# Attention scores from scaled 16-bit parts instead of fp32r, and part of the last exponentials rounded on VectorE

## The chip, the cores and the metric

The kernel runs on the 8 cores of one Trainium2 chip. Every core runs the same program on its own 256 rows of the output; nothing is exchanged between cores. The metric is device time in microseconds (us) of the slowest core. Before the change the median of 3 runs is 234.73 us (234.72 to 234.93). TensorE is called PE, VectorE DVE, ScalarE ACT, GpSimd POOL and SyncE SP, as in the profile.

## The reference

One macaron block on 2048 rows of 128 numbers: a gated feed-forward part, attention with 16 heads of 64, and the same feed-forward part again.

```
x = z
x = x + 0.5 * ffn(layernorm(x), w_gate, w_up, w_down)     # silu(x wg) * (x wu), then wd; int weights / 127
q = layernorm(x) @ wq @ fcq_w + fcq_b ; k, v likewise     # 16 heads of 64
x = x + (softmax(q k^T / 8) v) @ fco_w + fco_b
x = x + 0.5 * ffn(layernorm(x), w_gate, w_up, w_down)
```

All is fp32 in the reference.

## The kernel before

Every core computes the first feed-forward part and the keys and values for all 2048 rows, and queries for its own 256 rows. The factors of the heads are folded into the queries, so that all heads share one set of keys (64 numbers per row) and one of values.

**The head** (0 to about 60 us) does the layer norms, the first feed-forward part in 12 steps "H0 0" to "H0 11" (four groups of 512 rows, three chunks of the hidden size), its down projections "D0 0" to "D0 3", transposes of the normalised rows ("T0", "T1"), keys "K", values "V", queries "qp" and products of weights ("MH", "fqT", "fkT", "wvT", "wvS"). The order of these steps is written by hand, one list for each engine (TENSOR_BEFORE, SCALAR_BEFORE, VECTOR_BEFORE, POOL_BEFORE); each engine goes through its list strictly in that order. The steps that need a PSUM bank take four banks in turn, in the order of PE's list (FILLS, bank_and_use): the fifth step waits until the first one's bank has been read and given back. The names gen_full0 to 3 and gen_free0 to 3 in the rows of order below are the semaphores of these banks. A hidden step H0 k waits on PE for ACT and DVE to have emptied the two banks of step k - 2.

**The loop** goes over 64 steps. A block is a pair of heads: 2 heads times 256 queries are 512 columns, and there are 8 blocks of 8 steps. A step t takes 256 keys:

- scores(t) on PE: four matmuls of 512 columns, two for each 128 keys. Precision comes from splitting: KK holds each key's rounded part in partitions 0 to 63 and what rounding left in 64 to 127, QQ the rounded queries twice, QL what rounding left of the queries and, in two more rows, minus the shift (the maximum of a row), which K1 multiplies by 1.0. KK, QQ, QL and K1 are fp32r.
- ACT computes the exponential of the step's two banks twice: rounded to fp16 into Ph (a ring of 6 steps, line 702), and in fp32 into Pf (2 steps; the profile calls it work, line 712).
- POOL subtracts them: Pl = Pf - Ph in fp16 (line 540). From step 52 on (SHARED) POOL does one half and DVE the other (line 953). Pf(t + 2) on ACT waits for both to be done with Pf(t).
- products_hi(t) on PE multiplies the values by Ph, two matmuls; products_lo_and_sums(t) multiplies them by Pl and adds up the columns, 16 small matmuls that run four at a time side by side.

Beside that, PE computes each row's maximum ahead of time, 16 score tiles ("M", line 1048) for each block, two of them in each round as a pair of half-height matmuls (line 1056), and DVE takes the maximum of each tile (line 833). When a block's maxima are there, DVE makes the shift in six small stages, and SP moves it into QL by DMA. At a block's end ACT and DVE copy the sums out (lines 723, 959), SP moves them by DMA, and PE and DVE multiply and add the block's output ("out", lines 1262 and 914).

PE's order in the loop is written for rounds of four steps (DOUBLE_CYCLES): scores(t), M, scores(t+1), products_hi(t-2), M, products_hi(t-1), M, scores(t+2), M, products_hi(t), [out], scores(t+3), products_hi(t+1), pair, four times products_lo_and_sums (t-2 to t+1), pair. Every second round has the out job. scores(t+2) waits until Pf(t) is done and its two banks are free. From scores(58) on the order is written out by hand.

**The tail** is the end of the last block, the second feed-forward part and the store, from about 218 us on.

Of the kernel before, what the change touches and what calls it, by code (L numbers as in the profile page):

```python
# [77 lines left out]
def maxima(block, first, last):  # L78
# [154 lines left out]

def build(nc, z, wq, wk, wv, fcq_w, fcq_b, fck_w, fck_b, fcv_w, fcv_b, fco_w, fco_b, w_gate, w_up, w_down,
          out):
    ctx = ExitStack()
    with ctx:
# [1169 lines left out]
```

## Time and profile before

| | |
|---|---|
| median of the runs | 234.73 us |
| the profiled execution | 235.57 us |
| its span, slowest core | 233.4 us (cores 231.4 to 233.4) |
| PE busy | 223.2 us, 96% |
| DVE, ACT, POOL busy | 155.5, 175.3, 164.5 us |
| granted clock of PE | 1.0 in all of the 40 slices |
| chain that ended last | PE 87%, DVE 4%, DMA 2%, ACT 2% |

The span runs from the first to the last instruction of the slowest core; the profiled execution's own time is 2.2 us longer, and 0.84 us longer than the median. Busy PE says how long a matmul was somewhere in the array: they overlap, so that the distance from one start to the next is what a matmul costs, not its duration.

### The profile page before, as it was taken

The page shows a single profiled execution, that of the slowest core. Times are in us where ns is not written, and L with a number is a line of the kernel's source. Part 1 is how long each engine was busy: PE and PEld are TensorE (multiplying, and loading weights), DVE is VectorE, ACT ScalarE, POOL GpSimd, SP SyncE. Part 2 cuts the span into 40 slices and gives each one's busy share as a digit, 9 for nine tenths or more (in the row PEclk, how much of TensorE's full clock was granted, in tenths as well). Part 3 has the DMA queues.
Part 4 walks back from the last instruction along what each step waited for, and adds up shares of the span by engine and source line. Part 5 has one row for each costly group of instructions (what it writes and reads, how often), then busy time and mean ns, then how long its engine had stood idle before and what let it go on. Part 6 is the DMA issues. An engine that isn't in the chain of part 4 may idle for free.

```text
span 233.4 us, 4368 instructions; the slowest of 8 cores (231.4 to 233.4 us)
## 1 busy us (share of the span) xinstructions
PE 223.2 (96%) x1538; PEld 142.3 (61%) x1538; DVE 155.5 (67%) x373; ACT 175.3 (75%) x252; POOL 164.5 (70%) x128
## 2 busy tenths in 40 slices
PE   7899999999999999999999999999999999999972
PEld 7757678677664656557555665655656564545662
DVE  0699786998686577748747865875776575535442
ACT  2489999877895978688497857959777797997320
POOL 6346752817799789897968969888896986776010
PEclk9999999999999999999999999999999999999999
DMA  5870003253100000000000000000000000000000
GB/s 140 208 185 1 1 3 67 55 120 83 40 3 0 0 3 1 1 3 2 1 3 0 1 5 0 1 5 0 0 3 1 0 1 3 1 2 3 0 0 25
DMA packets 15240, 5.67 MB, mean 24 GB/s; under 512 B 9241, under 2 KB 14514, under 8 KB 15218
## 3 DMA queue, kind: packets, MB, share of 16 engines
q1 hardware_dynamic: 14274, 4.79, 10.5%
q10 hardware_dynamic: 944, 0.59, 1.0%
q8 instruction: 13, 0.21, 0.4%
q14 instruction: 9, 0.07, 0.1%
HBM read 3.09 MB, written 0.13 MB: 14 GB/s over the span
## 4 chain that ended last, share of the span: by engine, by line
PE 87%; DVE 4%; DMA 2%; ACT 2%; issue 2%; POOL 1%; POOLq 0%; ACTq 0%; DVEq 0%
PE banks L1233 14%; PE banks L1234 12%; PE banks L1302 12%; PE banks L1278 11%; PE banks L1048 9%; PE banks L1056 5%; PE banks L1041 5%; PE banks L1121 3%; PE banks L1262 3%; PE banks L1020 3%; DMA X<-in_z 2%; PE banks L1145 2%; PE banks L1157 2%; PE banks L1173 1%; PE banks L1200 1%
## 5 line engine op out<-in xcount | busy, mean ns | idle before, releaser
L540 POOL TENSOR_TENSOR Pl<-work,Ph 128x1024 f16<-128x1024 f32 (+1 forms) x63 | 126.3, 2029 | 23.1 <-ACT work L712 22.8
L833 DVE TENSOR_REDUCE pm<-banks 128x1 f32<-128x512 f32 x128 | 84.9, 687 | 38.1 <-PE banks L1056 23.4
L702 ACT ACTIVATE Ph<-banks 128x1024 f16<-128x1024 f32 x64 | 66.3, 1036 | 25.6 <-PE banks L1234 25.4
L712 ACT ACTIVATE work<-banks 128x1024 f32<-128x1024 f32 x63 | 65.6, 1041 | 0.6 <-POOL Pl L540 0.5
L1233 PE MATMUL banks<-QQ,KK 128*128 128x512 f32 x128 | 54.7, 428 | 1.1 <-DVE QL L898 0.5
L1234 PE MATMUL banks<-QL,K 66*128 66x512 f32 x128 | 50.8, 397 | 0.0
L1278 PE MATMUL banks<-Ph,TT 128*128 128x512 f16 x128 | 38.1, 384 | 0.0
L1048 PE MATMUL banks<-KK,QQ 128*128 128x512 f32 x80 | 36.7, 476 | 0.0
L1233 PEld LDWEIGHTS banks<-QQ,KK 128*128 128x128 f32 x128 | 24.2, 189 | 12.8 <-issue 5.4
L1302 PE MATMUL banks<-Pl,TT 128*32 128x512 f16 x256 | 31.0, 381 | 0.0
L1305 PE MATMUL banks<-Pl,ones 128*32 128x512 f16 x128 | 30.9, 381 | 0.0
L1305 PE MATMUL banks<-Ph,ones 128*32 128x512 f16 x128 | 30.9, 381 | 0.0
L1234 PEld LDWEIGHTS banks<-QL,K 66*128 66x128 f32 x128 | 24.3, 190 | 4.1
L1302 PEld LDWEIGHTS banks<-Pl,TT 128*32 128x32 f16 x256 | 11.2, 96 | 15.3 <-issue 5.0
L1048 PEld LDWEIGHTS banks<-KK,QQ 128*128 128x128 f32 x80 | 15.4, 196 | 7.8 <-issue 1.6
L1278 PEld LDWEIGHTS banks<-Ph,TT 128*128 128x128 f16 x128 | 7.8, 98 | 16.9 <-issue 13.9
L953 DVE TENSOR_TENSOR Pl<-work,Ph 128x512 f16<-128x512 f32 x11 | 9.8, 894 | 8.7 <-ACT work L712 7.5
L1312 PE MATMUL banks<-ident 128*128 128x128 f32 x90 | 13.7, 311 | 1.5 <-POOL ident L492 1.5
L1312 PEld LDWEIGHTS banks<-ident 128*128 128x128 f32 x90 | 12.7, 223 | 2.0 <-POOL ident L492 1.5
L1056 PE MATMUL banks<-K_below,QQ 64*128 64x512 f32 x24 | 12.1, 503 | 0.3 <-DVE pm L833 0.3
L1056 PE MATMUL banks<-KK,QQ 64*128 64x512 f32 x24 | 12.2, 508 | 0.0
L516 POOL TENSOR_SCALAR var_eps<-meanvar 128x4 f32<-128x4 f32 (+1 forms) x9 | 2.0, 227 | 14.3 <-DVE meanvar L759 13.9
(146 smaller groups left out, 309.0 us busy)
## 6 DMA issues: line engine op xcount, KB each, us to landing
X<-in_z SPq DMA_DIRECT2D x4, 256.0 KB, 7.2
QQ<-QQ SPq DMA_DIRECT2D x16, 64.0 KB, 2.0
fo_u<-in_fco_w SPq DMA_DIRECT2D x1, 512.0 KB
K<-KK SPq DMA_DIRECT2D x4, 128.0 KB, 2.3
K_below<-KK SPq DMA_DIRECT2D x4, 128.0 KB, 2.3
QL<-shift_parts SPq DMA_DIRECT2D x28, 1.0 KB, 2.0
moved_sums<-fo_u SPq DMA_DIRECT2D x28, 1.0 KB, 2.0
fq<-in_fcq_w SPq DMA_DIRECT2D x1, 256.0 KB, 4.1
```

The costliest lines, as they stand in the source:

```text
L540: nc.gpsimd.tensor_tensor(Pl[:, t % RING, part], Pf[:, t % 2, part], Ph[:, t % RING, part], ALU.subtract).then_inc(lo_ready, 1)
L702: nc.scalar.activation(Ph[:, t % RING, :].rearrange("p (k q) -> p k q", k=KPS), scores, ACT.Exp)
L712: nc.scalar.activation(Pf[:, t % 2, :].rearrange("p (k q) -> p k q", k=KPS), scores, ACT.Exp).then_inc(exp_done, 1)
L833: return nc.vector.reduce_max(pm[:, block_ % 2, tile, chunk:chunk + 1], full, AXX)
L1048: return nc.tensor.matmul(full, every(QQ, QB * block_ + first_of(tile)), KK[:, tokens(chunk)], start=True, stop=True)
L1056: return nc.tensor.matmul(full, every(QQ, QB * block_ + first_of(tile))[half(a), :], keys[half(a), tokens(chunk)], start=True, stop=True)
L1233: nc.tensor.matmul(S[t % 2][:, k, :], KK[:, keys], QQ[:, tokens(g)], start=True, stop=False)
L1234: last = nc.tensor.matmul(S[t % 2][:, k, :], K1[0:SCORE_ROWS, keys], QL[0:SCORE_ROWS, tokens(g)], start=False, stop=True)
L1278: nc.tensor.matmul(UB, TT[:, KPS * js + k, :, :].rearrange("p a d -> p (a d)"), Ph[:, s % RING, QB * k:QB * (k + 1)], start=js == 0 and k ...
L1302: nc.tensor.matmul(UB[rows, :], TT[:, KPS * js + k, 0, rows], lo, start=False, stop=final, skip_group_check=True)
L1305: last = nc.tensor.matmul(SUMB[32 * n:32 * (n + 1), :], ones16[:, :], part, start=first, stop=final)
L1312: nc.tensor.matmul(bank[:, 0:P], ident[:, :], ident[:, :], start=True, stop=True)
```

## The change

Keys, queries, their remainders and the shifts become fp16 (KK, K1, K_below, QQ, QL, shift_parts). So that nothing overflows, keys and queries are scaled by factors that the kernel finds in the head from the largest entries of the weights ("tallest": three reductions on DVE; "ranges": four transposes on PE, then eight small instructions on DVE; "scales": one matmul on PE, three small instructions on DVE), and every exponential undoes the scale with an operand read per partition, `scale=scales[:, 2:3]`. The shift is divided by 32768 and K1's rows hold 32768. The shift takes five stages instead of six.

In steps 54, 56, 58, 60 and 62 (ROUNDED_LATE) ACT computes only Pf; DVE rounds it into Ph (a copy of 128x1024 numbers), and PE, POOL and DVE wait for that (rounded).

```diff
@@ the lists of the head, two for PE and DVE; NO_BANK gains "tallest" @@
-    "H0 4", "wvT 0", "T0 2", "H0 5", "D0 0", "H0 6", "H0 7", "T0 3", "H0 8", "fkT 0", "wvS 0", "D0 1", "H0 9",
+    "H0 4", "wvT 0", "T0 2", "H0 5", "D0 0", "H0 6", "H0 7", "ranges 0", "T0 3", "H0 8", "fkT 0", "wvS 0", "D0 1", "H0 9",
...
+ROUNDED_LATE = [t for t in SHARED if t % 2 == 0 and t >= 2 * (TAIL_CYCLE + 1)]
...
-        QQ = sb("QQ", [P, BLOCKS * QB], F32R)
-        QL = sb("QL", [P, BLOCKS * QB], F32R)
+        QQ = sb("QQ", [P, BLOCKS * QB], F16)
+        QL = sb("QL", [P, BLOCKS * QB], F16)
...
@@ remainder (POOL) @@
                 pool.wait_ge(exp_done, t + 1)
+                if t in ROUNDED_LATE:
+                    pool.wait_ge(rounded, ROUNDED_LATE.index(t) + 1)
...
@@ probabilities (ACT) @@
-                nc.scalar.activation(Ph[:, t % RING, :].rearrange("p (k q) -> p k q", k=KPS), scores, ACT.Exp)
+                if t not in ROUNDED_LATE:
+                    nc.scalar.activation(Ph[:, t % RING, :].rearrange("p (k q) -> p k q", k=KPS), scores, ACT.Exp, scale=scales[:, 2:3])
...
                 nc.scalar.activation(Pf[:, t % 2, :].rearrange("p (k q) -> p k q", k=KPS), scores,
-                                     ACT.Exp).then_inc(exp_done, 1)
+                                     ACT.Exp, scale=scales[:, 2:3]).then_inc(exp_done, 1)
...
@@ around (DVE) @@
+                elif what == "tallest":
...
+                    nc.vector.tensor_reduce(tallest[:, 0:2], w_in[:, 0:2, :], AXX, ALU.max, apply_absolute_value=True)
+                    dve.wait_ge(fc_in["fkT"], 16)
+                    nc.vector.tensor_reduce(tallest[0:DK, 2:3], fk[:, :], AXX, ALU.max, apply_absolute_value=True)
...
+                    nc.vector.tensor_reduce(tallest[:, 3:4], fqT[:, :, :].rearrange("p c d -> p (c d)"), AXX, ALU.max,
+                                            apply_absolute_value=True).then_inc(tallest_ready, 1)
+                elif what == "ranges":
...
+                    full = take(dve, what, i)[0:1, :].rearrange("o (n p) -> o n p", p=P)
+                    link(nc.vector.tensor_reduce(bounds[:, :], full, AXX, ALU.max))
...
+                    nc.vector.reciprocal(scale_row[:, 0:2], ranges[:, :]).then_inc(free_of(what, i), 1)
+                elif what == "scales":
...
+                    nc.vector.tensor_copy(scales[:, :], take(dve, what, i)[:, 0:3]).then_inc(free_of(what, i), 1)
+                    wait_emptied(dve, what, i)
+                    nc.vector.tensor_scalar(wk_scaled[:, :], w_in[:, 1, :], scales[:, 0:1], None, ALU.mult)
+                    nc.vector.tensor_copy(TQ[DK:DK + 1, :], scales[DK:DK + 1, 1:2].to_broadcast([1, OWN])
+                                          ).then_inc(scales_ready, 1)
...
@@ lo_share (DVE) @@
+                if t in ROUNDED_LATE:
+                    nc.vector.tensor_copy(Ph[:, t % RING, :], Pf[:, t % 2, :]).then_inc(rounded, 1)
+                    dve.wait_ge(rounded, ROUNDED_LATE.index(t) + 1)
...
@@ around (PE) @@
+                elif what == "ranges":
...
+                    pe.wait_ge(tallest_ready, 1)
+                    for n in range(4):
+                        last = transpose(full[0:1, P * n:P * (n + 1)], tallest[:, n:n + 1])
+                elif what == "scales":
+                    wait_emptied(pe, "ranges", 0)
+                    pe.wait_ge(const_ready, 5)
+                    last = nc.tensor.matmul(full[:, 0:3], ones[0:1, :], scale_row[:, :], start=True, stop=True)
```

Three places where instructions move. First DVE in the head, before: X<-banks,X is a down projection D0, Ph<-banks,sg a hidden step H0, stats and meanvar a layer norm.

```order
L864 SCALAR_TENSOR_TENSOR X<-banks,X 128x512 [waits gen_full1]
L788 SCALAR_TENSOR_TENSOR Ph<-banks,sg 128x512 [waits silu_ready,up_full]
L788 SCALAR_TENSOR_TENSOR Ph<-banks,sg 128x512 [waits h_lo_ready,silu_ready,up_full]
L756 BN_STATS stats<-X 128x6 [waits gen_free1]
...
L829 TENSOR_TENSOR XTL<-banks,XT 128x512 [waits hi_ready,gen_full2]
L788 SCALAR_TENSOR_TENSOR Ph<-banks,sg 128x512 [waits h_lo_ready,silu_ready,up_full]
L864 SCALAR_TENSOR_TENSOR X<-banks,X 128x512 [waits gen_full1]
```

The same stretch of DVE after the change:

```order
L885 SCALAR_TENSOR_TENSOR X<-banks,X 128x512 [waits gen_full1]
L901 TENSOR_REDUCE tallest<-w_in 128x2 [waits watt_in,fill_ready]
L903 TENSOR_REDUCE tallest<-fk 64x1 [waits fkT_in]
L906 TENSOR_REDUCE tallest<-fqT 128x1 [waits gen_free2,gen_free1]
L811 SCALAR_TENSOR_TENSOR Ph<-banks,sg 128x512 [waits silu_ready,up_full]
L811 SCALAR_TENSOR_TENSOR Ph<-banks,sg 128x512 [waits h_lo_ready,silu_ready,up_full]
L779 BN_STATS stats<-X 128x6 [waits gen_free1]
...
L850 TENSOR_TENSOR XTL<-banks,XT 128x512 [waits hi_ready,gen_full3]
L811 SCALAR_TENSOR_TENSOR Ph<-banks,sg 128x512 [waits h_lo_ready,silu_ready,up_full]
L911 TENSOR_REDUCE bounds<-banks 1x4 [waits gen_full2]
...
L920 RECIPROCAL scale_row<-ranges 1x2
L885 SCALAR_TENSOR_TENSOR X<-banks,X 128x512 [waits gen_full2]
```

Three reductions stand ahead of H0 6, and the eight instructions of "ranges" (L911 to L920) ahead of D0 1. Second PE in the same stretch, before (transposes of T0 3, H0 8, fkT, wvS, and the first matmul of D0 1):

```order
L1020 MATMUL banks<-ident,XN 128x128 [waits scalar_xn_ready,gen_free2]
...
L1041 MATMUL banks<-XT,w_t 128x512 [waits silu_ready,gen_free0]
...
L1041 MATMUL banks<-XT,w_t 128x512 [waits h_ready]
...
L1020 MATMUL banks<-ident,fk 128x64 [waits fkT_in,gen_free3]
...
L1020 MATMUL banks<-ident,wvT_scaled 128x64 [waits gen_free3,gen_free0]
L1121 MATMUL banks<-w_down,work 128x128 [waits h_lo_ready,gen_free1]
```

And after, from the transposes of "ranges" on:

```order
L1077 MATMUL banks<-ident,tallest 1x128 [waits tallest_ready,gen_free2]
...
L1077 MATMUL banks<-ident,XN 128x128 [waits scalar_xn_ready,gen_free3]
...
L1098 MATMUL banks<-XT,w_t 128x512 [waits silu_ready,gen_free0]
...
L1098 MATMUL banks<-XT,w_t 128x512 [waits h_ready]
...
L1077 MATMUL banks<-ident,fk 128x64 [waits fkT_in,gen_free0]
...
L1077 MATMUL banks<-ident,wvT_scaled 128x64 [waits gen_free3,gen_free1]
L1178 MATMUL banks<-w_down,work 128x128 [waits h_lo_ready,gen_free2]
```

PE now waits for the reductions ahead of T0 3, and D0 1 takes the bank that "ranges" gives back. Third DVE in the last steps, before (Pl is a step's half of the subtraction, L959 the copy of a block's sums, L914 the output of block 6):

```order
L953 TENSOR_TENSOR Pl<-work,Ph 128x512 [waits product_done,exp_done] x5
L959 COPY fo_u<-banks 64x512 [waits product_done]
L953 TENSOR_TENSOR Pl<-work,Ph 128x512 [waits product_done,exp_done] x5
...
L914 SCALAR_TENSOR_TENSOR X<-banks,rsum,X 128x128 [waits job_full,dve_chain]
...
L953 TENSOR_TENSOR Pl<-work,Ph 128x512 [waits product_done,exp_done]
L928 TENSOR_TENSOR Pl<-work,Ph 128x512 [waits exp_done,product_done]
```

After, the end of the same stretch (steps 59 to 63):

```order
L1010 TENSOR_TENSOR Pl<-work,Ph 128x512 [waits product_done,exp_done]
L1007 CAST Ph<-work 128x1024 [waits product_done,exp_done]
L1010 TENSOR_TENSOR Pl<-work,Ph 128x512 [waits rounded]
L1010 TENSOR_TENSOR Pl<-work,Ph 128x512 [waits product_done,exp_done]
...
L968 SCALAR_TENSOR_TENSOR X<-banks,rsum,X 128x128 [waits job_full,dve_chain]
...
L1007 CAST Ph<-work 128x1024 [waits product_done,exp_done]
L1010 TENSOR_TENSOR Pl<-work,Ph 128x512 [waits rounded]
L982 TENSOR_TENSOR Pl<-work,Ph 128x512 [waits exp_done,product_done]
```

Each of the five even steps has a copy ahead of its subtraction, and that of step 62 stands behind the output of block 6.

## Rows read from the trace of the kernel before

**Rows 1.** Page: busy share of PE, and the chain that ended last.

```profile
PE 223.2 (96%) x1538; PEld 142.3 (61%) x1538; DVE 155.5 (67%) x373; ACT 175.3 (75%) x252; POOL 164.5 (70%) x128
PE 87%; DVE 4%; DMA 2%; ACT 2%; issue 2%; POOL 1%; POOLq 0%; ACTq 0%; DVEq 0%
```

**Rows 2.** Groups by form: busy us, mean ns | idle before and its releaser.

```profile
L833 DVE TENSOR_REDUCE pm<-banks 128x1 f32<-128x512 f32 x128 | 84.9, 687 | 38.1 <-PE banks L1056 23.4 <-PE banks L1048 14.0
L702 ACT ACTIVATE Ph<-banks 128x1024 f16<-128x1024 f32 x64 | 66.3, 1036 | 25.6 <-PE banks L1234 25.4
...
L1233 PEld LDWEIGHTS banks<-QQ,KK 128*128 128x128 f32 x128 | 24.2, 189 | 12.8 <-issue 5.4 <-ACT work L712 3.4 <-DMA QL<-shift_parts 0.2
...
L1278 PEld LDWEIGHTS banks<-Ph,TT 128*128 128x128 f16 x128 | 7.8, 98 | 16.9 <-issue 13.9 <-ACT work L712 1.9
...
L723 ACT COPY fo_u<-banks 128x512 f32<-128x512 f32 x7 | 4.1, 586 | 2.8 <-PE banks L1305 2.8
...
L689 ACT ACTIVATE GG<-banks,aback 128x512 f32<-128x512 f32 x4 | 2.5, 684 | 0.5 <-PE banks L1200 0.5
```

**Rows 3.** Timeline of PE, one round without out: start us, duration us.

```profile
115.39 0.51 PE L1233 MATMUL banks<-QQ,KK 128*128 128x512 f32 x1
...
121.06 0.40 PE L1233 MATMUL banks<-QQ,KK 128*128 128x512 f32 x1
...
121.54 0.61 PE L1278 MATMUL banks<-Ph,TT 128*128 128x512 f16 x2
122.07 0.51 PE L1056 MATMUL banks<-KK,QQ 64*128 64x512 f32 x1
...
122.51 0.39 PE L1302 MATMUL banks<-Pl,TT 128*32 128x512 f16 x2
...
122.74 0.38 PE L1302 MATMUL banks<-Pl,TT 128*32 128x512 f16 x2
...
122.95 0.38 PE L1302 MATMUL banks<-Pl,TT 128*32 128x512 f16 x2
...
124.35 0.51 PE L1056 MATMUL banks<-KK,QQ 64*128 64x512 f32 x1
...
124.79 0.51 PE L1233 MATMUL banks<-QQ,KK 128*128 128x512 f32 x1
```

**Rows 4.** Timeline of ACT, the same round: Ph(t) and Pf(t+1).

```profile
116.63 1.02 ACT L702 ACTIVATE Ph<-banks 128x1024 f16<-128x1024 f32 x1 [2.56 <-PE banks L1234]
...
119.36 1.04 ACT L712 ACTIVATE work<-banks 128x1024 f32<-128x1024 f32 x1
```

**Rows 5.** Timeline of DVE in the next round, one with out.

```profile
126.22 0.69 DVE L959 COPY fo_u<-banks 64x512 f32<-64x512 f32 x1
...
130.87 0.17 DVE L939 TENSOR_REDUCE qsum<-moved_sums 128x4 f32<-128x8 f32 x1 [0.18 <-DMA moved_sums<-fo_u]
```

**Rows 6.** Timeline of PE in that round: the pair's second half.

```profile
132.60 0.51 PE L1056 MATMUL banks<-K_below,QQ 64*128 64x512 f32 x1
```

**Rows 7.** Timeline of PE in the head: T0 3 and D0 1.

```profile
24.09 0.60 PE L1020 MATMUL banks<-ident,XN 128*128 128x128 f32 x4
...
26.19 1.51 PE L1121 MATMUL banks<-w_down,work 128*128 128x128 f16 x24
```

**Rows 8.** Timeline of DVE in the head: D0 0, H0 6 and H0 8.

```profile
22.57 0.69 DVE L864 SCALAR_TENSOR_TENSOR X<-banks,X 128x512 f32<-128x512 f32 x1 [0.19 <-PE banks L1121]
23.70 0.69 DVE L788 SCALAR_TENSOR_TENSOR Ph<-banks,sg 128x512 f32<-128x512 f32 x1 [0.44 <-ACT sg L608]
...
27.07 0.68 DVE L788 SCALAR_TENSOR_TENSOR Ph<-banks,sg 128x512 f32<-128x512 f32 x1
```

**Rows 9.** Timeline of all engines from 196.6 us: step 54's two halves.

```profile
196.71 0.69 DVE L953 TENSOR_TENSOR Pl<-work,Ph 128x512 f16<-128x512 f32 x1 [1.46 <-ACT work L712]
...
196.76 1.67 POOL L540 TENSOR_TENSOR Pl<-work,Ph 128x512 f16<-128x512 f32 x1 [2.06 <-ACT work L712]
```

**Rows 10.** Busy time in 8 to 10 us: length; PE, PEld, DVE, ACT, POOL, granted clock.

```profile
8.00:10.00 2.00, 1.54 (x14) 1.35 (x13) 1.31 (x6) 0.59 (x2) 0.66 (x1) 1.00 0.68 171
```

More of the change, by code:

```diff
@@ L30 @@
 T_RANGE = 32768.0
+K_RANGE = 512.0
+Q_RANGE = 32768.0
+SHIFT_UNIT = 32768.0
+SMALLEST = 1e-9
 OWN = SEQ // CORES
@@ L302, in build @@
         aback = sb("aback", [P, 1])
+        tallest = sb("tallest", [P, 4])
+        bounds = sb("bounds", [1, 4])
+        query_terms = sb("query_terms", [1, 2])
+        ranges, scale_row = sb("ranges", [1, 2]), sb("scale_row", [1, 3])
+        scales = sb("scales", [P, 3])
+        wk_scaled = sb("wk_scaled", [P, DK])
         GG = sb("GG", [P, HEADS * EMBED])
         bout = sb("bout", [P, EMBED])
-        KK = sb("KK", [P, SEQ], F32R)
-        K1 = sb("K1", [P, SEQ], F32R)
+        KK = sb("KK", [P, SEQ], F16)
+        K1 = sb("K1", [P, SEQ], F16)
         TT = sb("TT", [P, TILES, 2, DK], F16)
@@ L648, in around @@
                 elif what == "TQ":
-                    nc.scalar.copy(TQ[0:DK, :].rearrange("k (p u) -> k u p", u=OWN_TILES), take(
-                        act, what, i)[0:DK, 0:OWN].rearrange("k (u p) -> k u p", u=OWN_TILES)).then_inc(free_of(what, i), 1)
+                    act.wait_ge(scales_ready, 1)
+                    nc.scalar.activation(TQ[0:DK, :].rearrange("k (p u) -> k u p", u=OWN_TILES), take(
+                        act, what, i)[0:DK, 0:OWN].rearrange("k (u p) -> k u p", u=OWN_TILES), ACT.Copy,
+                                         scale=scales[0:DK, 1:2]).then_inc(free_of(what, i), 1)
                 elif what == "fkT":
@@ L665, in around @@
                     nc.scalar.activation(MH[:, own, :], full[:, :, 0:P], ACT.Copy, scale=DK ** -0.5)
-                    nc.scalar.copy(key_bias[:, own, :], full[:, :, P:HEAD_COLUMNS]).then_inc(free_of(what, i), 1)
+                    act.wait_ge(scales_ready, 1)
+                    nc.scalar.activation(key_bias[:, own, :], full[:, :, P:HEAD_COLUMNS], ACT.Copy,
+                                         scale=scales[0:DK + 1, 0:1]).then_inc(free_of(what, i), 1)
                 elif what == "wvS":
@@ L695, in probabilities @@
                 act.wait_ge(scores_ready, t + 1)
-                if t >= RING:
+                if t >= RING and t not in ROUNDED_LATE:
                     act.wait_ge(product_done, t + 1 - RING)
@@ L1143, in around @@
                     wait_emptied(pe, "T1", i)
-                    pe.wait_ge(watt_in, 16 * 4)
-                    last = nc.tensor.matmul(full[0:DK, :], w_in[:, 1, :], X1T[:, own], start=True,
+                    pe.wait_ge(scales_ready, 1)
+                    last = nc.tensor.matmul(full[0:DK, :], wk_scaled[:, :], X1T[:, own], start=True,
                                             stop=True)
```

81 lines of the change are left out of this document (49 added, 32 removed).

## The prediction

> **What bounds the kernel now.** I read the page first: PE is busy 96% of the span and makes 87% of the chain that ended last [rows 1]. So a change pays where it shortens PE's sequence, and costs where PE is made to wait. Then the groups by form [rows 2], for the price of each kind of instruction, and then the timeline of PE over one round of four steps [rows 3], where the distance between starts counts, not the duration. The round from 115.39 to 124.79 us takes 9.40 us. In it two score matmuls take 121.54 - 121.06 = 0.48, so 0.24 each in fp32r, while a group of fp16 matmuls takes 122.95 - 122.74 = 0.21 to 0.215. The half-height pair takes 0.44 (122.07 to 122.51, and 124.35 to 124.79), and the reader is to see that this is more than a matmul: its weights, 189 ns in fp32r [rows 2], are loaded in the open, since the pair follows matmuls of another shape. Last ACT in the same round [rows 4]: Ph(t) starts 1.24 us after the round, Pf(t+1) ends at 119.36 + 1.04 = 120.40, 5.01 us after it, and only 0.18 later, at 121.06 - 0.48 = 120.58, PE's scores(t+3) begins, which needs those two banks. ACT idles [rows 2 and 4] but stands just behind PE on this path.
>
> **The change, part by part.**
>
> *Scores in 16 bits, on PE.* A round has 16 score matmuls and 4 single maxima: 20 x 0.022 = 0.45 us. Each of its two pairs loads 98 instead of 189 ns of weights and streams 0.022 faster: 0.11, so 0.23 for both; the first matmul behind a pair some 0.07. PE alone would save 0.75 us in a round.
>
> *The operand of the exponentials, on ACT.* L689 reads its scale from memory as the new exponentials do, L723 doesn't; both do 512 columns, 684 and 586 ns [rows 2]. So each exponential takes 0.098 longer, and starts come not 0.91 (2.73 for three, rows 4) but 1.0 us apart. From a round's start to the end of Pf(t+1) it is then 5.01 + 4 x 0.098 - 0.1 (scores(t) are done earlier) = 5.3. PE would come to scores(t+3) at 5.19 - 16 x 0.022 - 0.07 = 4.77. It waits 0.5 us, and the round gains 0.25 instead of 0.75.
>
> *Rounds with out.* The second half of their pair starts at 132.60 [rows 6], 7.81 after the round began, and needs a bank that DVE frees when it has added the output. That work starts with the sums' reduction, which came after the sums' DMA: from the copy at 126.22 to 130.87 it is 4.65 us [rows 5]. The copy follows the pair at the end of the round before, and none of this gets faster but that pair's 0.1. The 0.5 us that PE saves ahead of it is waited away, and 0.2 behind it stays: 0.3 in all.
>
> From 65 to 193.5 us there are 13 rounds, 7 without and 6 with out; I take 0.3 for each: **3.9 us saved**. Bounds: 0.1 a round (1.3), and PE's full 0.75 (9.8).
>
> *The head.* Three reductions stand on DVE between D0 0 (22.57) and H0 6 [rows 8]. A reduction of 512 numbers takes 0.687 [rows 2], one of 8 numbers 0.17 [rows 5]: 1.03 ns a number, so 0.29 for 128, 1.22 for 1024 and 0.70 for 520, 2.2 us, some 2.0 where they overlap as neighbours. They end at about 25.25. PE's transposes of "ranges" wait for that, where T0 3 began at 24.09 [rows 7]; four of them are 0.45 us (T0 3's four take 0.60 to the last one's end), so T0 3 starts at 25.75, 1.7 late. This delay alone would be paid by D0 1 too, at 27.85 instead of 26.19. But D0 1 takes the bank of "ranges", which DVE gives back behind H0 8 and eight small instructions. DVE has no room: its wait of 0.44 ahead of H0 6 is all that the reductions fill, so H0 8 ends not at 27.75 [rows 8] but at 27.75 + 2.0 - 0.44 = 29.3; a reduction of 512 (0.69) and seven of 0.17, three of them overlapping, make 1.7 more. DVE's rows overlap their neighbours by up to 0.08, six times: I take 30.6. D0 1 on PE is 4.4 us late, and all that follows in PE's strict order with it; the matmul of "scales" adds about 0.1, like a transpose. DVE's three instructions of "scales" (about 0.8 us) are hidden where DVE waits for the late D0 2; without that cover they are paid. SP's and POOL's lists are the same, their DMAs half the bytes. **4.5 us lost** (2.5 if the small instructions run denser and H0 8 isn't held, 5.5 with "scales" in the open).
>
> The head holds 18 single maxima on PE in 14 places. They save 18 x 0.022 and, in each place, 0.09 of weights in the open: 1.7. DVE's 0.69 for each maximum holds some of it; **1.4 saved** (0.6 to 1.7). The shift's five stages instead of six save 0.2 once at most; not counted.
>
> *The last steps.* ACT leaves out five exponentials. But Pf has two buffers, so Pf(t+2) waits for POOL and DVE to be done with Pf(t): now exponential 1.13, DVE's copy c, POOL's half 1.67 (where DVE goes first) and three hand-overs of 0.05 [rows 9]. POOL's 1.67 beside DVE's 0.69 shows that the two don't run side by side. The copy itself stands in no row. L953 takes 0.69 for half as many numbers from two operands; the same rate over 1024 gives 0.69 + 0.53 = 1.22. So c lies between 0.69, or a little under it, and 1.22; the two steps take 3.6 to 4.2, where ACT's four exponentials took 3.64 before. I take 0.8, near the row of the same buffers: 3.75, 0.1 a round lost, 0.5 in all. The some 40 score matmuls from step 54 on save 0.9 on PE. **0.4 saved** (from 1.5 saved to 2.2 lost).
>
> The Trainium skill says (VectorE: DVE Perf Modes, "The perf-mode tier table") that an fp32 copy from SBUF to SBUF runs at two numbers a cycle, 1227 ns for 2048. By it an estimate of c is about 0.7 and the last steps would save 0.9; no row here shows such a copy.
>
> **Sum:** 4.5 - 1.4 - 3.9 - 0.4 = -1.2 us. The profiled execution took 235.57 (span 233.4 and 2.2 around it), 0.84 over the median; the same difference on the median gives 234.73 - 1.2 = **233.5 us**.
>
> **Rivals.**
>
> *PE sets the pace throughout (faster).* If scores(t+3) doesn't wait and the sums' DMA comes earlier, all 13 rounds gain some 0.65: 8.4 instead of 3.9, so 229.0. For it: the chain is 87% PE. Against it: the 0.18 us of room in rows 3 and 4, and four times 0.098.
>
> *The copy's loop holds the end (slower).* Place: steps 54 to 62. With c = 1.22 and POOL behind DVE each time, two steps take 4.17, five rounds lose 2.6, and step 62's copy stands behind the output of block 6, 0.5 more. Against the 0.9 of PE: +2.2 instead of -0.4, so 236.1. It decides from c = 1.0 on, where the loss eats the rest of the gain. For it: POOL's 1.67. Against it: before, not every one of these steps is bound by ACT.
>
> *The clock falls in the head (slower).* PE would stand for 1.2 us ahead of "ranges" and 2.6 ahead of D0 1. If the granted clock then falls from 2.4 to 1.2 GHz, every us of PE's work costs one more until it rises; 3 us of such work and the time is 236.5. It decides from 1.2 us of it. Against it: from 8 to 10 us PE idles 0.46 and the clock stays 1.00 [rows 10], but no row shows one stand of 2.6.
>
> *Head as said, rounds gain 0.2 or less:* 3.9 becomes 2.6, so 234.8, no change.
>
> **Chances.** Forecast 0.48 (232.3 to 234.4), PE sets the pace 0.18, the copy's loop 0.13, the clock 0.09, no change 0.12. What a measurement can tell is 0.2%, 0.47 us: faster than 234.26 has nearly all of the forecast and of the first rival, 0.62; within, 0.15; slower, 0.23. The range takes in the bounds of the rounds and of the head on one side and both slower cases on the other: 229.8 to 236.2.
>
> **What will show it.** Right: 0.215 between score matmuls; exponentials near 1.13 us; PE waiting about 0.5 us for ACT in rounds without out, at 9.1 to 9.2 us; out rounds near 10.2; D0 1 on PE at about 30.5 with over 2 us of idle PE ahead of it; the copy 0.7 to 0.9. Wrong: rounds under 8.9 us, D0 1 before 28.5, a granted clock under 1.00 between 25 and 40 us, or steps 54 to 62 slower than before.

## The result, and the profile after

The changed kernel takes 247.14 us (median of four), the kernel before in the same runs 234.72. One of the four executions, 265.86 us, fell into a slower state of the chip, as single executions of other kernels here did too; the median of the other three is 246.79, and all ratios leave such executions out. The ratio is 1.0518 (95% interval 1.0483 to 1.0554): some 12.1 us slower where 1.2 us faster was forecast, and outside the range. The page of the slowest core (span 244.3 us), to be held against [rows 1]:

```profile
PE 222.8 (91%) x1544; PEld 115.6 (47%) x1544; DVE 176.1 (72%) x385; ACT 181.3 (74%) x247; POOL 163.8 (67%) x128
PE 56%; DVE 17%; issue 8%; ACT 7%; DMA 4%; SPq 4%; POOL 2%; POOLq 0%; DVEq 0%; ACTq 0%
```

The first line is the busy time, the second the chain that ended last. PE is as busy as before (222.8 us against 223.2), though each of its score matmuls is shorter: something made it slower elsewhere. And DVE, 4% of the chain before, makes 17% of it. To find the places, I compared the starts of one and the same matmul of each step in the two timelines of PE, the first with QL of scores(t). (e3 is an experiment below: the change without its two stalls.)

| QL matmul of step | before, us | after, us | after is later by | e3, us | e3 is later by |
|---|---|---|---|---|---|
| 0 | 60.88 | 69.68 | 8.80 | 60.43 | -0.45 |
| 5 | 70.12 | 78.96 | 8.84 | 69.72 | -0.40 |
| 8 | 78.91 | 93.10 | 14.19 | 77.87 | -1.04 |
| 52 | 188.07 | 201.28 | 13.21 | 184.03 | -4.04 |
| 63 | 211.61 | 222.87 | 11.26 | 205.45 | -6.16 |
| end of the span | 233.4 | 244.3 | 10.9 | 227.7 | -5.7 |

So 8.8 us are lost in the head, 5.4 between steps 5 and 8, in one place; all that comes later gains, 3.3 us in all. The granted clock has both places (columns: length; PE, PEld, DVE, ACT, POOL busy; granted clock; DMA share; GB/s):

```profile
25.00:30.00 5.00, 2.60 (x21) 1.74 (x21) 4.90 (x18) 3.87 (x7) 3.53 (x7) 1.00 0.01 2
30.00:35.00 5.00, 2.94 (x25) 2.69 (x26) 2.10 (x5) 0.00 (x0) 1.74 (x2) 0.59 0.00 0
35.00:40.00 5.00, 5.00 (x22) 2.47 (x21) 3.68 (x14) 2.72 (x7) 1.33 (x3) 0.72 0.01 3
40.00:45.00 5.00, 5.00 (x44) 3.57 (x43) 2.44 (x10) 4.46 (x10) 0.84 (x4) 1.00 0.00 0
...
80.00:85.00 5.00, 2.70 (x36) 0.95 (x35) 4.26 (x6) 2.70 (x3) 5.00 (x3) 1.00 0.00 0
85.00:90.00 5.00, 3.96 (x10) 1.33 (x11) 2.96 (x5) 1.50 (x2) 0.36 (x1) 0.56 0.06 0
90.00:95.00 5.00, 5.00 (x19) 2.04 (x18) 2.76 (x4) 3.78 (x5) 4.25 (x2) 0.76 0.00 0
```

Twice PE's busy time falls first (2.60 of 5 us, 2.70 of 5 us), then the clock goes from 2.4 to 1.2 GHz. Before, it was 1.0 in all slices.

**The first place, the head.** PE's timeline (start, duration; in brackets the idle time before, and what ended it), to be held against [rows 7]:

```profile
25.18 0.60 PE L1077 MATMUL banks<-ident,tallest 128*1 128x128 f32 x4 [1.06 <-DVE tallest L906]
25.61 0.60 PE L1077 MATMUL banks<-ident,XN 128*128 128x128 f32 x4
...
32.06 2.74 PE L1178 MATMUL banks<-w_down,work 128*128 128x128 f16 x24 [4.29 <-DVE scale_row L920]
34.60 0.63 PE L1098 MATMUL banks<-XT,w_t 128*128 128x512 f16 x1
35.03 0.63 PE L1098 MATMUL banks<-XTL,w_t 128*128 128x512 f16 x1
```

D0 1 begins at 32.06, after a stand of 4.29 us (forecast: 30.5, and 2.6 us), and then its 24 matmuls take 2.74 us instead of 1.51, and those of H0 9 stand 0.43 apart instead of 0.216. Now DVE and POOL while PE stands:

```profile
29.48 2.26 POOL L547 TENSOR_TENSOR work<-Ph,work 128x512 f16<-128x512 f32 x2
...
29.51 0.13 DVE L914 TENSOR_SCALAR query_terms<-bounds 1x1 f32<-1x1 f32 x1
29.57 1.07 DVE L916 SCALAR_TENSOR_TENSOR query_terms<-bounds 1x1 f32<-1x1 f32 x1
30.68 1.08 DVE L918 TENSOR_TENSOR ranges<-query_terms 1x1 f32<-1x1 f32 x1
31.79 0.15 DVE L919 TENSOR_TENSOR scale_row<-ranges 1x1 f32<-1x1 f32 x1
```

L916 and L918 work on one number each. They take 1.07 and 1.08 us, and end when POOL's two subtractions end (the row of POOL adds up both; the second ends at 29.48 + 2.26 = 31.74). L919, of the same kind, has POOL idle beside it and takes 0.15.

**The second place, block 1's shift.** DVE, POOL and PE from 79 us on:

```profile
81.70 0.16 DVE L816 TENSOR_REDUCE shift<-tops 128x4 f32<-128x8 f32 x1
81.89 1.41 DVE L832 TENSOR_SCALAR shift_parts<-shift 128x4 f16<-128x4 f32 x1
83.34 2.04 DVE L834 SCALAR_TENSOR_TENSOR shift_parts<-shift,shift_parts 128x4 f16<-128x4 f32 x1
85.30 1.27 DVE L854 TENSOR_REDUCE pm<-banks 128x1 f32<-128x512 f32 x2
...
79.05 6.31 POOL L558 TENSOR_TENSOR Pl<-work,Ph 128x1024 f16<-128x1024 f32 x3
...
86.03 0.60 PE L1113 MATMUL banks<-K_below,QQ 64*128 64x512 f16 x1 [3.34 <-DVE pm L854]
86.57 0.61 PE L1299 MATMUL banks<-QQ,KK 128*128 128x512 f16 x1
```

The two instructions that replaced three reductions handle 4 numbers per partition. They take 1.41 and 2.04 us, each until one of POOL's three subtractions (2.1 us each) ends, the last at 79.05 + 6.31 = 85.36. In the kernel before, the reductions in their place took 0.16 us each beside the same running POOL:

```profile
73.44 0.16 DVE L812 TENSOR_REDUCE shift_parts<-shift 128x4 fp32r<-128x4 f32 x1
73.63 0.16 DVE L793 TENSOR_REDUCE shift_parts<-shift 128x4 f32<-128x8 f32 x1
...
70.19 4.22 POOL L540 TENSOR_TENSOR Pl<-work,Ph 128x1024 f16<-128x1024 f32 x2
```

Behind the two instructions wait two maxima on DVE, and for their bank the second half of PE's pair: 3.34 us, and the clock falls behind it. DVE's two in the group view, and three others (busy us, mean ns | idle before):

```profile
L834 DVE SCALAR_TENSOR_TENSOR shift_parts<-shift,shift_parts 128x4 f16<-128x4 f32 x8 | 11.3, 1409 | 0.1
L832 DVE TENSOR_SCALAR shift_parts<-shift 128x4 f16<-128x4 f32 x8 | 3.9, 482 | 0.3
...
L725 ACT ACTIVATE Ph<-banks,scales 128x1024 f16<-128x1024 f32 x59 | 66.4, 1125 | 23.0 <-PE banks L1300 22.9
L1299 PEld LDWEIGHTS banks<-QQ,KK 128*128 128x128 f16 x128 | 12.7, 99 | 24.7 <-ACT work L735 7.1 <-issue 5.7 <-DMA QL<-shift_parts 3.0
L1007 DVE CAST Ph<-work 128x1024 f16<-128x1024 f32 x5 | 3.8, 765 | 2.3 <-ACT work L735 2.3
```

The lower three are as forecast, to be held against [rows 2]: the exponential 1036 to 1125 ns (1.13 said), the weights 189 to 99, the copy 0.765 us (0.8 said).

### The profile page after: what moved, and what is told of

The parts are those of the page before. It is cut to its first block, busy times and chain, and to the rows that moved or that the text cites. A ratio compares the mean times of both kernels' runs of the same rounds, so it can differ in the third digit from the quotient of the medians.

```text
span 244.3 us, 4391 instructions; the slowest of 8 cores (241.7 to 244.3 us)
## 1 busy us (share of the span) xinstructions
PE 222.8 (91%) x1544; PEld 115.6 (47%) x1544; DVE 176.1 (72%) x385; ACT 181.3 (74%) x247; POOL 163.8 (67%) x128
## 4 chain that ended last, share of the span: by engine, by line
PE 56%; DVE 17%; issue 8%; ACT 7%; DMA 4%; SPq 4%; POOL 2%; POOLq 0%; DVEq 0%; ACTq 0%
PE banks L1370 9%; PE banks L1299 6%; DVE pm L854 6%; PE banks L1300 5%; PE banks L1346 4%; PE banks L1098 4%; PE banks L1113 4%; PE banks L1178 4%; PE banks L1380 4%; PE banks L1105 4%; DMA moved_sums<-fo_u 3%; SPq L490 3%; ACT work L735 3%; PE banks L1077 3%; DVE X L968 3%
## 5 line engine op out<-in xcount | busy, mean ns | idle before, releaser
L854 DVE TENSOR_REDUCE pm<-banks 128x1 f32<-128x512 f32 x128 | 83.9, 686 | 33.0 <-PE banks L1113 17.2
L725 ACT ACTIVATE Ph<-banks,scales 128x1024 f16<-128x1024 f32 x59 | 66.4, 1125 | 23.0 <-PE banks L1300 22.9
L735 ACT ACTIVATE work<-banks,scales 128x1024 f32<-128x1024 f32 x63 | 71.1, 1128 | 3.8 <-POOL Pl L558 2.9
L1299 PE MATMUL banks<-QQ,KK 128*128 128x512 f16 x128 | 49.8, 389 | 2.6 <-DVE QL L952 1.0
L1300 PE MATMUL banks<-QL,K 66*128 66x512 f16 x128 | 49.6, 388 | 0.0
L1105 PE MATMUL banks<-KK,QQ 128*128 128x512 f16 x80 | 29.9, 390 | 1.2 <-DVE pm L854 0.9
L1299 PEld LDWEIGHTS banks<-QQ,KK 128*128 128x128 f16 x128 | 12.7, 99 | 24.7 <-ACT work L735 7.1
L1300 PEld LDWEIGHTS banks<-QL,K 66*128 66x128 f16 x128 | 12.7, 99 | 10.9 <-issue 0.8
L626 ACT ACTIVATE sg<-banks 128x512 f32<-128x512 f32 (+1 forms) x15 | 8.3, 555 | 7.7 <-PE banks L1098 6.7
L1113 PE MATMUL banks<-K_below,QQ 64*128 64x512 f16 x24 | 9.5, 396 | 4.5 <-DVE pm L854 3.3
L834 DVE SCALAR_TENSOR_TENSOR shift_parts<-shift,shift_parts 128x4 f16<-128x4 f32 x8 | 11.3, 1409 | 0.1
```

The lines of the kernel that those rows point to most:

```text
L725: nc.scalar.activation(Ph[:, t % RING, :].rearrange("p (k q) -> p k q", k=KPS), scores, ACT.Exp, scale=scales[:, 2:3])
L735: nc.scalar.activation(Pf[:, t % 2, :].rearrange("p (k q) -> p k q", k=KPS), scores, ACT.Exp, scale=scales[:, 2:3]).then_inc(exp_done, 1)
L854: return nc.vector.reduce_max(pm[:, block_ % 2, tile, chunk:chunk + 1], full, AXX)
L1105: return nc.tensor.matmul(full, every(QQ, QB * block_ + first_of(tile)), KK[:, tokens(chunk)], start=True, stop=True)
L1113: return nc.tensor.matmul(full, every(QQ, QB * block_ + first_of(tile))[half(a), :], keys[half(a), tokens(chunk)], start=True, stop=True)
L1299: nc.tensor.matmul(S[t % 2][:, k, :], KK[:, keys], QQ[:, tokens(g)], start=True, stop=False)
```

## The experiments

Theory: DVE's instructions with two operands in SBUF, and some with one, wait for POOL's running instruction; PE stands behind them, and behind the finding of the scales; its clock falls after such a stand. Rivals: the stands come from the order of the steps alone, or from ACT's longer exponentials, or the clock falls for a reason of its own. All ratios are against the kernel before (some 235.2 us beside each); what an experiment gives back against the changed kernel is the difference of the two ratios times 235.

**e1: the shift by reductions again.** The 32768 is left out, which these data bear:

```diff
-                    done = nc.vector.tensor_scalar(shift_parts[:, 0, :], shift[:, :], 1.0 / SHIFT_UNIT, None, ALU.mult)
+                    done = nc.vector.tensor_reduce(shift_parts[:, 0, :], shift[:, :, 0:1], AXX, ALU.max)
...
-                    done = nc.vector.scalar_tensor_tensor(shift_parts[:, 1, :], shift[:, :], 1.0 / SHIFT_UNIT,
-                                                          shift_parts[:, 0, :], ALU.mult, ALU.subtract)
+                    done = nc.vector.tensor_reduce(shift[:, :, 1], shift_parts[:, 0, :].unsqueeze(2), AXX, ALU.max,
+                                                   negate=True)
...
+                    with nc.allow_low_precision(reason="two numbers"):
+                        done = total(shift_parts[:, 1, :], shift[:, :, :])
```

> The changed kernel, but the two parts of the shift are made by reductions again (six stages, the shift not divided by 32768, K1's rows 1.0), so that no instruction of DVE in the shift reads two SBUF operands. Port theory (DVE's two-operand instructions wait until POOL's running subtraction ends, the stand of 3.3 us on PE behind block 1's shift and the fall of the clock after it come from that): each stage takes 0.15 to 0.20 us, PE's stand at 82.7 us goes with the clock's fall, worth the 5.4 us that steps 5 to 8 lost; each of the six out rounds gets some 0.3 shorter. 247.1 - 5.4 - 1.8 = 239.9, range 239 to 241.5. Rival (the shift stalls PE because all its stages stand together, whatever each takes, or ACT's longer exponentials put PE to stand): the stand stays, 245 or more.

Measured: 239.15 us, 1.0172 (1.0133 to 1.0211), 8.1 us back. The stages beside the same running POOL, and the stretch in which PE stood:

```profile
L816 DVE TENSOR_REDUCE shift_parts<-shift 128x4 f16<-128x8 f32 x8 | 1.3, 162 | 0.3
L832 DVE TENSOR_REDUCE shift_parts<-shift 128x4 f16<-128x4 f32 x8 | 1.3, 157 | 0.3
...
75.00:100.00 25.00, 24.39 (x162) 10.34 (x160) 18.03 (x38) 22.60 (x24) 22.73 (x13) 1.00 0.03 1
```

One stage more, each of 0.16 us, all at the same place and one behind the other: the order isn't the cause, the form of the instructions is. The rival falls.

**e2: the scale factors as constants.** The steps ranges and scales are out of both lists; of tallest only the product of the key weights with their factor (wk_scaled) stays.

> The changed kernel with the two scale factors as constants (4.0 and 0.5): the steps tallest, ranges and scales are left out, only the product of the key weights with its factor stays. Theory (PE's two stands of 1.1 and 4.3 us in the head let the clock fall, and both are paid): the granted clock stays 1.00 until block 1's shift, the head loses under 0.5 us against before instead of 8.8. 247.1 - 8.6 = 238.5, range 237 to 240. Rival (the clock falls from 30 to 37 us for another reason than the stand): 2.7 more, 241.2. The shift's stand in block 1 stays as it is.

Measured: 238.37 us, 1.0129 (1.0096 to 1.0162), 9.1 us back, the clock 1.00 up to 70 us.

**e3: both.**

> Both edits together: fixed scale factors, shift by reductions. What is left of the change is fp16 scores, the scale operand of the exponentials and the five roundings on DVE. If the head's stand and the shift are the whole loss: 234.7 - 0.3 (single maxima) - 2.6 (rounds, some 0.2 each) - 1.9 (last steps) = 230 to 232, about 3 us under the kernel before. Rival (the exponentials' 0.09 more each set the loop's pace, so that nothing comes back there): 233 to 234.5.

Measured: 229.67 us, 0.9763 (0.9734 to 0.9791), 0.3 us under the range, 17.7 us under the changed kernel and 5.5 under the one before. The two edits add up (8.1 + 9.1 = 17.2), so these two places are the whole loss, and what remains of the change is worth some 5.5 us. The table above shows where: 3.6 from step 5 to 52, 2.1 from there to 63. PE still waits for ACT at scores(t+3). By the starts it is 0.4 us where 0.5 was forecast: two matmuls of 0.215 from 117.52 on would bring it to 117.95.

```profile
117.52 0.59 PE L1318 MATMUL banks<-Ph,TT 128*128 128x512 f16 x2
118.35 0.39 PE L1271 MATMUL banks<-QQ,KK 128*128 128x512 f16 x1 [0.24 <-ACT work L736]
...
L736 ACT ACTIVATE work<-banks,scales 128x1024 f32<-128x1024 f32 x63 | 71.2, 1131 | 3.6 <-POOL Pl L559 2.7 <-PE banks L1272 0.9
```

**e4: the kernel before, with only the last stages of the shift in the new form.**

```diff
-                    done = nc.vector.tensor_reduce(shift_parts[:, 0, :].bitcast(F32R), shift[:, :, 0:1], AXX, ALU.max)
+                    done = nc.vector.tensor_scalar(shift_parts[:, 0, :].bitcast(F32R), shift[:, :, 0], 1.0, None, ALU.mult)
...
-                    done = total(shift_parts[:, 1, :], shift[:, :, :])
+                    done = nc.vector.scalar_tensor_tensor(shift_parts[:, 1, :], shift[:, :, 0], 1.0,
+                                                          shift_parts[:, 0, :], ALU.mult, ALU.subtract)
```

> The kernel before, fp32r throughout, in which only the shift's last two stages are changed: one tensor_scalar and one scalar_tensor_tensor with two SBUF operands in place of three reductions. Port theory: each of the latter takes 1 to 2 us instead of 0.16 wherever POOL is subtracting, block 1's shift holds DVE some 3 us and PE with it, and if the clock falls behind that stand the loss doubles: 237 to 241. Rival (the port matters only for the faster fp16 loop, where DVE is later): 234.7 to 235.3.

Measured: 254.39 us, 1.0814 (1.0785 to 1.0843): 19 us lost with two instructions a block on 4 numbers per partition, three times the most that I expected.

```profile
L811 DVE SCALAR_TENSOR_TENSOR shift_parts<-shift,shift_parts 128x4 f32<-128x4 f32 x8 | 14.2, 1776 | 0.1
L809 DVE TENSOR_SCALAR shift_parts<-shift 128x4 fp32r<-128x4 f32 x8 | 11.7, 1461 | 0.3
...
L1054 PE MATMUL banks<-K_below,QQ 64*128 64x512 f32 x24 | 12.4, 516 | 9.8 <-DVE pm L831 5.7 <-DVE X L912 4.1
```

The pair's second half waits 9.8 us where it waited 0.3 before. By the starts of the steps, block 1's shift costs 5.3 us, the next block's again 5.3 (PE stands 1.0 us at its pair, and the clock is at 0.72 from 100 to 112 us), and those of the four blocks after it 2.3 each, 1.0 of it a stand at the pair. That was my error of size; the sign and the place are the theory's.

**e5: e3 without the rounding on DVE.**

> The kernel with fixed scale factors and the shift by reductions (e3), in which ACT computes both exponentials in all steps again: no rounding on DVE in steps 54 to 62. In e3 steps 52 to 63 on PE took 21.4 us where the kernel before took 23.5. If the copy's loop (1.13 + 0.77 + POOL's half) is what makes the last steps faster, about 1.0 of these 2.1 goes back and the rest (fp16 score matmuls) stays: 229.7 + 1.0 = 230.7, range 230.2 to 231.3. Rival (the copy only takes ACT's place and the gain is PE's): 229.5 to 229.9.

Measured: 231.03 us, 0.9813 (0.9796 to 0.9830). The rounding is worth some 1.2 us of the whole; from scores(54) to (62) PE takes 15.8 us without it, 13.9 with it, and 15.7 in the kernel before. So in the last steps the whole gain is the rounding's and none the matmuls': without it ACT holds them, its exponentials follow each other 1.00 us apart from 190.72 us to the end of this stretch, with no wait.

**e6: e3 with `scale=0.5`, a constant, in the exponentials.**

> e3 with the exponentials' scale written as a constant (0.5) instead of an operand read per partition. If the operand's 0.09 us holds the loop: exponentials take 1.04 us, PE's wait at scores(t+3) falls from some 0.5 to 0.1 us, rounds without out take 8.75 to 8.85 us instead of 9.16, out rounds stay near 10.3, since the sums' DMA and DVE hold them: 229.7 - 2.5 = 227.2, range 226.5 to 228. Rival (DVE's maxima or POOL hold these rounds too): 229 or more.

Measured: 226.56 us, 0.9632 (0.9599 to 0.9666), the fastest version.

```profile
L736 ACT ACTIVATE work<-banks 128x1024 f32<-128x1024 f32 x63 | 65.7, 1044 | 5.1 <-POOL Pl L559 3.9 <-PE banks L1272 1.1
```

The operand's 0.087 us goes from each exponential, 3.1 us from the kernel; a round without out takes 8.80 us (steps 22 to 26, 112.82 to 121.62) where e3 takes 9.16, an out round 10.27 against 10.30.

**e7 and e9: PE kept busy during its stand in the head.** Matmuls of the identity ahead of D0 1 of the changed kernel, 38 in e7, 18 in e9.

> The changed kernel with 38 small matmuls of the identity on PE between the transposes of wvS and D0 1, into a bank that H0 9 overwrites: about 4.2 us of work that nobody needs, in the place of the stand of 4.3 us. It tells the stand from the fall of the clock. If the fall follows from the stand, D0 1 starts at 32.1 us as before, its 24 matmuls take 1.5 and not 2.56 us, H0 9 and H0 10 run 0.216 apart, and 2.7 us come back: 247.1 - 2.7 = 244.4, range 243.8 to 245.2. Rival (the clock falls for another reason there): 247.

Measured: 250.20 us, 1.0633 (1.0585 to 1.0681). The filler was mis-sized: each matmul took 0.23 us, D0 1 began 4.2 us later than in the changed kernel. But the clock stayed at 1.00. So once more, shorter:

> As e7_kept_busy, with 18 instead of 38 matmuls of the identity: there each of them cost 0.223 us on PE and not 0.11, so that the filler took 8.6 us and D0 1 began at 36.3 us, while the clock stayed at 1.00 from 25 to 50 us. With 18 the filler ends at about 31.7, before DVE gives the bank back at 32.0, and D0 1 starts at 32.1 as in the changed kernel. If the fall of the clock follows from the stand, the 2.7 us of half speed go: 247.1 - 2.7 = 244.4, range 243.8 to 245.5. Rival (the head gains and block 1's stand takes it back, or the short stand of 0.3 us that is left is enough for the clock to fall): 246.5 or more.

```profile
30.00:35.00 5.00, 4.92 (x51) 3.90 (x49) 2.90 (x6) 0.89 (x3) 1.81 (x2) 1.00 0.00 2
35.00:40.00 5.00, 5.00 (x47) 3.74 (x46) 3.77 (x15) 3.99 (x11) 1.70 (x4) 1.00 0.01 3
...
32.13 1.51 PE L1182 MATMUL banks<-w_down,work 128*128 128x128 f16 x24
```

D0 1 starts where it did (32.13 against 32.06) and takes 1.51 instead of 2.74 us; every step from 0 to 5 is 2.70 us earlier than in the changed kernel. So 2.7 of the head's 8.8 us are the clock, and it falls because PE stands. The time is 245.82 us, 1.0461 (1.0425 to 1.0498), 1.3 and not 2.7 under the changed kernel. The profiled execution loses the rest at a place that the filler doesn't touch (core 3, the slowest):

```profile
182.44 0.16 DVE L993 TENSOR_REDUCE qsum<-moved_sums 128x4 f32<-128x8 f32 x1 [1.86 <-DMA moved_sums<-fo_u]
...
184.16 0.39 PE L1113 MATMUL banks<-K_below,QQ 64*128 64x512 f16 x1 [1.59 <-DVE X L968]
```

On all eight cores the DMA of this block's sums lands 1.1 to 1.6 us later than in the changed kernel, and PE stands 1.3 to 1.9 us behind DVE's output of the block, where it stands 0.3 at most there. On four cores, the slowest among them, the clock falls behind this stand (0.89 from 180 to 195 us), on the other four it doesn't, though all run the same program. Why the DMA is late, and why the clock falls on these four, stays open.

**e8: the finding of the scales moved, shift by reductions.** The reductions in three places on DVE, ranges behind T1 0, scales behind V 0, K 0 and qp 0 behind D0 3.

> The whole change with the shift by reductions and with the finding of the scales moved: DVE's three reductions stand in three places (behind ln0 1, D0 1 and H0 9), the transposes of ranges behind T1 0 on PE, the matmul of scales behind V 0, K 0 and qp 0 behind D0 3, and the two-operand instructions of ranges are written with one tensor operand and a scalar per partition. The key bias is scaled by DVE at c instead of ACT at MH. If the head's loss was only the stand and the clock: e3 plus 0.55 us of PE's own work (transposes, the matmul) plus what of DVE's 4.4 us isn't hidden, about 1: 229.7 + 1.5 = 231.2, range 230.2 to 233, clock 1.00 from 0 to 60 us. Rival (DVE has no room in the head wherever these stand, PE waits over 2 us and the clock falls): 235 or more.

Measured: 238.76 us, 1.0158 (1.0109 to 1.0208), like e1. A miss: the rival was right. In this order PE waits 0.88 us ahead of D0 3 and then 3.02 us for rows that DVE normalised too late (ln1 2 stood behind D0 3 there), and the clock falls to 0.72 and 0.74:

```profile
46.76 0.63 PE L1079 MATMUL banks<-ident,XN 128*128 128x128 f32 x4 [3.02 <-ACT XN L644]
```

**e10, e11, e12: a version to use.** Only the keys' factor is found, from wk; the queries' is twice its inverse, so that the exponentials undo a constant 0.5. The three differ in where the steps stand.

> A version built from what the runs showed: shift by reductions; only the keys' factor is found, from the largest entry of wk (one small reduction behind ln0 1, one transpose behind the weights' transposes, four small instructions of DVE behind H0 1, the matmul behind H0 3), the queries' factor is twice its inverse, so that the exponentials undo a constant 0.5 with no operand. It guarantees less than the change does: queries have no bound of their own. Against e6 (226.6, both factors constants) it adds 0.35 us on PE and 1.6 us on DVE between 10 and 20 us, where DVE waits some 2 us: 227.0, range 226.4 to 228.0, clock 1.00 throughout. Rival (DVE has no room there either, as in e8): 229 or more.

Measured: 231.46 us (six executions, 229.0 to 233.2), 0.9798 (0.9757 to 0.9839). A miss, in the rival's range but by a cause that I hadn't named:

```profile
DVE tallest L905 <- DMA w_in<-in_wv: 4.1, 1, 4.1
```

DVE stood for 4.1 us on the slowest core until a small weight had landed, and for 1.1 to 2.7 us on the others.

> As e10_key_factor, with the finding of the keys' factor later. In e10 DVE stood for 1.1 us on one core and 4.1 us on another until the DMA of the small weights had landed (at 11.9 and 13.6 us), everything behind it on DVE was late, PE with it, and on the second core the clock fell to 0.66 from 10 to 20 us. Here the reduction stands behind H0 1 (at 15 us), the transpose behind the biases', the small instructions behind H0 4, the matmul behind H0 6 and its readers behind D0 0, where DVE waits 0.5 us before H0 6. If that wait was the whole loss: 226.6 plus 0.35 us of PE's own work = 227.0, range 226.4 to 228.0, clock 1.00. Rival (DVE's 1.6 us between 15 and 24 us are paid by PE): 228 to 229.

Measured: 229.33 us, 0.9769 (0.9747 to 0.9791), a miss again, past the rival's range too: the DMA's wait is gone, but PE waits 0.72 us at H0 8 for DVE.

> As e11_key_factor_later, with the matmul of scales behind H0 8 on PE and its three readers on DVE behind D0 1 instead of ahead of H0 6. In e11 they made H0 6 late on DVE and PE waited 0.72 us at H0 8, which put the whole loop 1.5 to 1.8 us behind e6. Behind D0 1 DVE waited 0.67 us for PE in e3, and the keys' weights are read only at 34 us. If that is the loss: PE waits nowhere between 15 and 40 us, the first scores begin within 0.6 us of e6's, and the time is 226.6 + 0.6 = 227.2, range 226.5 to 228.2. Rival (H0 9 on DVE is late now, and PE waits at H0 11): 228.5 or more.

Measured: 228.32 us, 0.9704 (0.9681 to 0.9727): 7 us under the kernel before, and faster than both kernels, 1.7 us behind e6 and 0.1 us over the range. PE does wait between 15 and 40 us: against e6, 0.7 us is lost ahead of D0 1, which with one more step in the turn of banks waits for DVE's part of T0 3 (27.58 us, 0.64 idle), and 0.4 at H0 11, the rival's place. These 0.4 come from an instruction on DVE that I had taken for 0.28 us, as the changed kernel shows it; behind it stands H0 9, for which PE waits at H0 11:

```profile
28.91 2.29 POOL L548 TENSOR_TENSOR work<-Ph,work 128x512 f16<-128x512 f32 x2
...
30.19 1.15 DVE L920 COPY TQ<-scales 1x256 f32<-1x256 f32 x1
```

The copy of 256 numbers takes 1.15 us and ends 0.14 us behind POOL (28.91 + 2.29 = 31.20).

## Why the prediction was wrong

**The step that failed most: the shift's stages, "save 0.2 once at most; not counted".** They cost 8.1 us (e1). A row that bears on it was on record: [rows 9] shows POOL's half at 1.67 us beside DVE's 0.69, and I wrote that the two don't run side by side. But I used it for the copy in the last steps only, and priced L832 and L834 by their 4 numbers. In [rows 9] it is POOL that waits, since DVE began first. The trace of the kernel before shows the other order too, which I overlooked: where POOL begins first, DVE's half takes 1.12 instead of 0.69 us.

```profile
202.26 1.16 POOL L540 TENSOR_TENSOR Pl<-work,Ph 128x512 f16<-128x512 f32 x1 [0.16 <-ACT work L712]
...
202.85 1.12 DVE L953 TENSOR_TENSOR Pl<-work,Ph 128x512 f16<-128x512 f32 x1
```

A two-operand instruction beside a POOL that is busy for 70% of the span [rows 1] should have been given POOL's 2.1 us as its upper bound, for each of the eight blocks, and block 1's shift, where PE needs DVE's next maximum at once, as its place. The Trainium skill says it outright (SBUF — State Buffer, "Who interferes with whom"): a DVE instruction with two SBUF inputs contends with a GpSimd instruction that reads SBUF, copies, casts and tensor_scalar may contend as well, and tensor_reduce never does on this chip. The trace agrees on each that it shows: 1.07 and 2.04 us, 1.41 and 1.15, and 0.16 for reductions of the same size.

**The head, 4.5 lost: measured 9.2** (8.8 in the table, where the 0.45 of the maxima below is taken off). The mechanism was right, step by step: T0 3 1.5 us late (1.7 said), D0 1 the bank's prisoner behind H0 8 and eight small instructions. Three terms were too small. Two of the eight instructions took 1.07 and not 0.17 us (+1.8); the other steps were a little faster than I had them (-0.3), so that D0 1 was 5.9 and not 4.4 us late. The clock fell: that was a rival of its own with a chance of 0.09, though the forecast itself held a stand of 2.6 us and no row showed that PE can stand so long unpunished; it cost 2.7 (e9). And the scales' matmul cost 0.45, not 0.1: the trace has it as two matmuls, with a wider distance ahead of them and behind (e9: 0.78 us from the last matmul of H0 10 to the second of MH 0, 0.33 before).

**The single maxima of the head, 1.4 saved: 0.45 measured** (e3 begins scores(0) 0.45 us ahead of the kernel before; 0.15 of this lead is there ahead of the first maximum). Up to 57.9 us the 19 maxima gain 0.7 us, some 0.04 each where I took 0.022 and 0.09 in the open for most: most of a single maximum's weights must have been hidden already. Then 0.5 goes back, since PE waits 1.01 instead of 0.54 us for the first shift, which DVE now casts to fp32 once more for PE's transposes. I hadn't counted that instruction, and it is one more of those that wait: 8 numbers per partition, 0.68 us, until POOL's subtraction ends (57.33 + 0.66 = 57.99).

```profile
57.35 0.68 DVE L928 CAST first_shift<-shift_parts 128x8 f32<-128x8 f16 x1
...
57.33 0.66 POOL L565 TENSOR_TENSOR QL<-handed,QQ 64x256 f16<-64x256 f32 x1
```

**The rounds, 3.9 saved: 3.6 in e3** over steps 5 to 52, and by the way that was said. Rounds without out take 9.16 us (9.1 to 9.2 said), out rounds 10.30 (10.2 said); exponentials 1.13. With a constant for the operand, e6 gains 0.36 more in each round without out and next to nothing in an out round, as the two limits said. In the changed kernel only 1.0 us arrives from step 8 to 52, where e3 gains 3.0: its out rounds take 10.60, since there L834 holds DVE for 1.35 us ahead of the maxima that PE's pair waits for.

**The last steps, 0.4 saved: 2.1 in e3.** The copy was right (0.765). The loop around it was not: two steps took 3.5 us on average (13.9 for eight) where I had 3.75, and the kernel before 3.9 where I had 3.64 from ACT's exponentials alone (ACT also copies a block's sums in these steps); the 0.9 us of PE, which I added, never arrives (e5).

**Sum.** Without the two stalls the rest of the sum is 5.7 saved, and e3 measured 5.5. That they are so close is partly luck: the maxima gave 1.0 less than I had and the rounds 0.3 less, the last steps 1.7 more, and some 0.5 goes back between step 63 and the end of the span. The forecast was some 13 us too low: 8.1 for the shift, which stood in the sum at nothing, and 4.7 for the head (9.2 instead of 4.5), of which 2.7 is the clock, a rival that I left out of the sum.

## What to carry to other kernels

Price a small instruction by its neighbour, not by its size: on a busy chip two instructions on 4 numbers cost 8 to 19 us, because DVE's form with two SBUF operands (and some copies, casts and tensor_scalar) waited for POOL and PE waited for DVE; written as reductions over an axis of one, the same values cost 0.16 us each. When a step makes PE stand for some us, put the clock's fall into the sum and not among the rivals. And a bound once read from a row holds for every instruction of that form: go through the diff for all of them.

## What the runs showed of the hardware

The clock's fall isn't the same on all cores: in the changed kernel the mean granted clock from 25 to 40 us is 0.89 on three cores and 0.77 on five, by the same program and behind the same stand of 4.3 us; and in e4 on the slowest core the first stand of 1.0 us in an out round goes with a fall (0.72 from 100 to 112 us), the four like it in later blocks leave it at 1.00 (from 112 to 200 us). On two other cores of e4 the first one leaves it at 1.00 too. What tells them apart stays open. DVE's wait for POOL is not a matter of shares: L918 and seven of the eight L834 end 0.01 to 0.02 us behind the end of POOL's running instruction, whenever they began (the first L834 began ahead of POOL's and took 0.16). With one of the two operands in PSUM there was no wait: L811 took its usual 0.67 us from 24.95 us on, while POOL subtracted from 24.04 to 25.19. Of the forms with one operand, a tensor_scalar on 4 numbers (L832, 1.41 us) and a copy of 256 (L920 in e12, 1.15) waited so, a tensor_scalar on one number (L914, 0.13) didn't; a copy like L920 (L926 of the changed kernel, 0.28) didn't wait either, beside POOL's power on 4 numbers, which the runs don't explain. And dense fp16 work on all eight cores ran at a granted clock of 0.999 to 1.000 over the whole span in e6.
